# Four query sets of a group's first iteration formed together, and the group loop written out

### What does this kernel compute?

```python
slots = layernorm(x)
k, v = rmsnorm(ctx) @ Wk.T, rmsnorm(ctx) @ Wv.T
for _ in range(3):
    q = rmsnorm(slots) @ Wq.T
    attn = softmax(q @ k.T / sqrt(128), axis=slots)
    attn = attn / (attn.sum(tokens) + eps)
    slots = gru_cell(attn @ v, slots)
x = x + slots
probs = softmax(layernorm(x) @ router.T); keep the two largest of 8
x = x + sum over experts e: weight_e * (gelu(layernorm(x) @ w1[e].T) @ w2[e].T)
```

### Which lines change?

Two things are done together. The hardware loops go: every group is written out with constants (`for i in range(NPAIR): body(i, i < NPAIR - 1)` on each engine). And the four query sets of the first iteration are made at once, at the place where set 0 alone was made; `queries_at` gives a set only from m = 4 on. The sums of squares then use `ycols` as scratch and four columns of PSUM bank `gru_ps[:, 0]`, the four query blocks fill `gru_ps[:, 1]`, the scaled rows go to `normed`, and the four turned blocks fill `gru_ps[:, 0]`. Semaphores that counted one per set count four.

```diff
-            return m if rest == 0 and m < GSTEPS else None
+            return m if rest == 0 and NG <= m < GSTEPS else None
...
+            def first_queries(i):
+                wait(pe, h_squared, nth(i, GSTEPS, NG))
+                for m in range(NG):
+                    pe.matmul(gru_ps[0:GW, 0, m:m + 1], ycols[:, m * GW:(m + 1) * GW], ones[:, 0:1], start=True, stop=True)
+                for m in range(NG):
+                    mm = pe.matmul(gru_ps[0:GW, 1, m * D:(m + 1) * D], h[:, m, :], wqk[:, :], start=True, stop=True)
+                mm.then_inc(q_mm, NG)
+            def turn_first_q(i):
+                wait(pe, q_ready, nth(i, GSTEPS, NG))
+                for m in range(NG):
+                    mm = pe.transpose(gru_ps[:, 0, m * GW:(m + 1) * GW], normed[:, m, :], ident[0:GW, 0:GW])
+                mm.then_inc(q_turned, NG)
...
                     if more and n == QUERIES_AT:
-                        queries(i + 1, 0)
+                        first_queries(i + 1)
                     if more and n == TURN_Q_AT:
-                        turn_q(i + 1, 0)
+                        turn_first_q(i + 1)
...
-            with pe.Fori(0, NPAIR - 1) as i:
-                body(i, True)
-            body(NPAIR - 1, False)
+            for i in range(NPAIR):
+                body(i, i < NPAIR - 1)
...
+            def first_square_h(i):
+                nc.scalar.activation(ycols[:, :], hflat, ACT.Square).then_inc(h_squared, NG)
+            def first_sum_of_squares(i):
+                wait(act, q_mm, nth(i, GSTEPS, NG))
+                nc.scalar.activation(first_ms[:, :], gru_ps[0:GW, 0, 0:NG], ACT.Identity, bias=h_eps[:, :], scale=1.0)\
+                    .then_inc(h_ms_ready, NG)
+            def scale_first_q(i):
+                wait(act, h_rstd_ready, nth(i, GSTEPS, NG))
+                for m in range(NG):
+                    ins = nc.scalar.activation(normed[:, m, :], gru_ps[0:GW, 1, m * D:(m + 1) * D], ACT.Copy,
+                                               scale=first_rstd[:, m:m + 1])
+                ins.then_inc(q_ready, NG)
+            def first_qk_hi(i):
+                wait(act, q_turned, nth(i, GSTEPS, NG))
+                nc.scalar.activation(qk[:, :, HI, :], gru_ps[:, 0, 0:PW].rearrange("p (g w) -> p g w", g=NG), ACT.Copy,
+                                     scale=key_scale[:, :]).then_inc(qk_hi_ready, NG)
...
+            def first_rstd_h(i):
+                wait(pool, h_ms_ready, nth(i, GSTEPS, NG))
+                nc.gpsimd.tensor_tensor(first_rstd[:, :], first_ms[:, :], mhalf[0:GW, 0:NG], ALU.pow)\
+                    .then_inc(h_rstd_ready, NG)
...
+            def first_qk_lo(i):
+                wait(dve, qk_hi_ready, nth(i, GSTEPS, NG))
+                nc.vector.scalar_tensor_tensor(out=qk[:, :, LO, :],
+                                               in0=gru_ps[:, 0, 0:PW].rearrange("p (g w) -> p g w", g=NG),
+                                               scalar=key_scale[:, :], in1=qk[:, :, HI, :],
+                                               op0=ALU.mult, op1=ALU.subtract).then_inc(qk_ready, NG)
```

More of the change, by code:

```diff
@@ L282, in load_ctx @@
                 r = b % RAW
-                src = ctx[batch_of(j, b):batch_of(j, b) + 1] if isinstance(j, int) else ctx[bass.ds(batch_of(j, b), 1)]
-                src = src.rearrange("o (p c) d -> p (o c) d", c=CHUNKS)
+                src = ctx[batch_of(j, b):batch_of(j, b) + 1].rearrange("o (p c) d -> p (o c) d", c=CHUNKS)
                 if b >= RAW:
                     wait(sp, rows_ready, nth(j, PAIR, b - RAW + 1))
-                elif not (isinstance(j, int) and j == 0):
+                elif j > 0:
                     wait(sp, rows_ready, nth(j, PAIR, b + RAW * (raw_uses(b) - 1) + 1 - PAIR))
@@ L518, in _ @@
                 if k == 3:
-                    queries(0, 0)
+                    first_queries(0)
                 if k == 6:
-                    turn_q(0, 0)
+                    turn_first_q(0)
             pe.wait_ge(wtile_copied, 2 * WTILES)
@@ L552, in body @@
                 mm.then_inc(logits_ready, 1)
-                if not isinstance(i, int) or i == 0:
+                if i == 0:
                     pe.wait_ge(wtile_copied, 2 * WTILES)
@@ L644, in _ @@
                 if k == 2:
-                    square_h(0, 0)
+                    wait(act, cols_ready, nth(0, LN_PER, 1))
+                    first_square_h(0)
                 if k == 3:
-                    sum_of_squares(0, 0)
+                    first_sum_of_squares(0)
                 if k == 5:
-                    scale_q(0, 0)
+                    scale_first_q(0)
                 if k == 6:
-                    qk_hi(0, 0)
+                    first_qk_hi(0)
             def body(i, more):
@@ L735, in body @@
                         copy_turned(i + 1, PAIR - 1, t)
-            with act.Fori(0, NPAIR - 1) as i:
-                body(i, True)
-            body(NPAIR - 1, False)
+            for i in range(NPAIR):
+                body(i, i < NPAIR - 1)
         @block.gpsimd
@@ L823, in body @@
                         if e == EXPERTS - 2:
-                            rstd_h(i + 1, 0)
+                            first_rstd_h(i + 1)
                         if e == 3:
                             rstd_rows(nth(i + 1, LNT_PER, RT))
-            with pool.Fori(0, NPAIR - 1) as i:
-                body(i, True)
-            body(NPAIR - 1, False)
+            for i in range(NPAIR):
+                body(i, i < NPAIR - 1)
         @block.vector
@@ L940, in _ @@
                 if k == 7:
[L941 removed]
+                    first_qk_lo(0)
             def wide(a):
@@ L1080, in body @@
                         if n == TURN_Q_AT + 4:
-                            qk_lo(i + 1, 0)
-            with dve.Fori(0, NPAIR - 1) as i:
-                body(i, True)
-            body(NPAIR - 1, False)
+                            first_qk_lo(i + 1)
+            for i in range(NPAIR):
+                body(i, i < NPAIR - 1)
 _INS = ['x', 'ctx_1024', 'L0_xattn_Wq', 'L0_xattn_Wk', 'L0_xattn_Wv', 'L0_xattn_gru_wih', 'L0_xattn_gru_whh',
```

20 lines of the change are left out of this document (9 added, 11 removed).

### Where does the old version spend its time?

The page is one execution under the profiler, slowest core; times in us unless marked ns, Lnnn a source line. Parts: engine busy times, 40 slices in busy tenths (PEclk is TensorE's granted clock), DMA queues, the critical chain, the costliest instruction groups (busy, mean ns, idle before and its releaser), DMA issues.

```text
span 857.9 us, 31055 instructions
## 1 busy us (share of the span) xinstructions
PE 662.3 (77%) x12876; PEld 571.3 (67%) x12876; DVE 685.1 (80%) x1406; ACT 526.1 (61%) x1048; POOL 529.2 (62%) x446
## 2 busy tenths in 40 slices
PE   2656899958676499985767569998676859998697
PEld 1545899845555499984556569997364659998476
DVE  5786899977986499996979559998697869999476
ACT  3664566648676256664858436666576755666375
POOL 5973787884574177878465237888565717787300
PEclk9767799988998599998989869999698989999799
DMA  8754000001310400000221130000031100000000
GB/s 176 182 146 134 3 4 3 4 12 42 102 41 2 122 3 4 3 4 11 74 72 38 38 85 4 3 5 3 12 108 37 38 12 3 5 3 3 2 2 12
DMA packets 15456, 33.45 MB, mean 39 GB/s; under 512 B 1411, under 2 KB 10259, under 8 KB 15307
## 3 DMA queue, kind: packets, MB, share of 16 engines
q1 hardware_dynamic: 15307, 31.36, 14.0%
HBM read 30.29 MB, written 0.92 MB: 36 GB/s over the span
## 4 chain that ended last, share of the span: by engine, by line
issue 31%; PE 25%; POOL 20%; DVE 18%; ACT 4%; DMA 2%; SPq 1%; POOLq 0%; ACTq 0%; DVEq 0%
POOL ctx_raw L755 8%; POOL ctx_rstd L753 7%; PE score_ps L418 5%; PE upd_ps L431 5%; DVE soft L1016 4%; DVE score_ps L992 3%; PE upd_ps L436 3%; PE score_ps L478 3%; PE score_ps L465 2%; DVE top L985 2%; PE gru_ps L399 2%; PE gru_ps L400 2%; DVE qk L890 1%; POOL attn L807 1%; DMA soft<-in_L_ffn_w_dram 1%
## 5 line engine op out<-in xcount | busy, mean ns | idle before, releaser
L807 POOL TENSOR_TENSOR attn<-soft,attn 125x672 f16<-125x672 f32 x96 | 140.6, 1464 | 29.5 <-ACT attn L674 28.6
L478 PEld LDWEIGHTS score_ps<-w_t,hidden 128*128 128x128 f16 x1536 | 103.6, 104 | 59.4 <-DVE hidden L1052 37.3
L813 POOL TENSOR_TENSOR soft<-soft,rden 125x672 f32<-125x672 f32 x96 | 126.0, 1312 | 24.3 <-DVE rden L1010 24.3
L478 PE MATMUL score_ps<-w_t,hidden 128*128 128x128 f16 x1536 | 116.8, 231 | 28.9 <-DVE hidden L1052 28.9
L1052 DVE TENSOR_TENSOR hidden<-hid,hidden 128x448 f16<-128x448 f32 x128 | 99.4, 785 | 48.2 <-ACT hidden L702 47.6
L418 PE MATMUL score_ps<-qk,ctx_cols 128*128 128x56 f16 x3456 | 113.5, 192 | 10.5 <-DVE qk L890 5.6
L755 POOL TENSOR_TENSOR ctx_raw<-ctx_raw,ctx_rstd 125x1536 f32<-125x1536 f32 x32 | 116.9, 3652 | 2.5
L418 PEld LDWEIGHTS score_ps<-qk,ctx_cols 128*128 128x128 f16 x3456 | 106.4, 99 | 12.6 <-issue 9.8
L985 DVE TENSOR_REDUCE top<-score_ps 125x12 f32<-125x672 f32 x96 | 81.9, 853 | 38.7 <-PE score_ps L418 33.6
L431 PE MATMUL upd_ps<-attn,ctx_rows 126*128 126x56 f16 x3456 | 108.1, 189 | 3.3 <-POOL attn L807 3.0
L465 PE MATMUL score_ps<-ycols,w_t 128*128 128x448 f16 x384 | 105.4, 393 | 5.1 <-ACT hid L707 5.1
(11 more groups left out here) (127 smaller groups left out, 1220.1 us busy)
## 6 DMA issues: line engine op xcount, KB each, us to landing
ctx_raw<-in_ctx_dram SPq DMA_DIRECT2D x32, 672.0 KB
soft<-in_L_ffn_w_dram SPq DMA_DIRECT2D x16, 256.0 KB, 5.0
ctx_raw<-in_ctx_dram SPq DMA_DIRECT2D x32, 78.0 KB
x_in<-in_x_dram SPq DMA_DIRECT2D x4, 224.0 KB, 2.7
out_dram<-acc SPq DMA_DIRECT2D x4, 224.0 KB, 3.2
soft<-in_L_xattn_gru_wih_dram SPq DMA_DIRECT2D x1, 192.0 KB, 3.6
soft<-in_L_xattn_gru_whh_dram SPq DMA_DIRECT2D x1, 192.0 KB, 3.8
ctx_rows<-hidden SPq DMA_DIRECT2D x1, 144.0 KB
```

Source lines behind the costliest of these rows:

```text
L478: mm = pe.matmul(score_ps[:, 2 + e % 2, t * D:(t + 1) * D], hidden[:, n % HRING, hp, t * ROWS:t * ROWS + D], w2_t[:, wp, e, c * D:(c + 1) ...
L807: nc.gpsimd.tensor_tensor(attn[0:TP, s % 3, LO], soft[0:TP, s % 4], attn[0:TP, s % 3, HI], ALU.subtract).then_inc(attn_ready, 1)
L813: nc.gpsimd.tensor_tensor(a, a, rden[0:TP, s % 2].unsqueeze(2).to_broadcast([TP, CHUNKS, SLOTS]), ALU.mult).then_inc(soft_ready, 1)
```

### How long did it take before?

| | |
|---|---|
| median of 3 runs | 862.6 us |
| the profiled execution | 859.8 us |
| span of its instructions | 857.9 us |
| busy share of the span | PE 77%, PEld 67%, DVE 80%, ACT 61%, POOL 62% |
| mean granted TensorE clock | 0.894 of full speed |
| instructions | 31055 |

### Did it help?

Faster: a run takes 3.9% less time than it did.

The changed kernel took 831.2 us (median of 4 runs, 826.99 to 836.23); the kernel before took 863.89 beside it (862.13 to 869.9). The ratio is 0.9612, 95% interval 0.9538 to 0.9686: 3.9% faster. The forecast was 833 us with a range of 822 to 845, so the time came out as forecast. Most terms of its sum did not, and their misses cancel in part.

The account below looks back on a forecast made before the run. The query chain through four engines was taken to bound the early rounds, with loop jumps adding stops. Savings of 30.5 and 1.0 us less 1.6 lost gave 29.9 off the 862.6 us median: 833 us predicted, range 822 to 845.

Parts of the forecast that it names:

- What bounds the early rounds: Attention's first rounds: query chain now; afterwards softmax through POOL and ACT, then PE, 13.8 to 17.3 us, 14.8 taken.
- The saving of 30.5: Four groups' stretches from first scores' end to first `inv_sum`, 89.7 to 59.2 us: loop 18.1, query chain 12.4.
- The loop's stops: Start of groups 2 and 3: PE's unexplained waits, 3.92 and 2.11 us in group 3, read as the jump's price.
- The forecast's fifth case: Rival "Slower than before", whole kernel: written-out code makes engines stop, 14 stops use up the saving; chance 0.03.
- 0.4 us in the prologue: Prologue: the added query work, mostly hidden behind existing waits, costs 0.4 us, one of four such places.
- 0.4 us in each FFN stage: Three FFN stages: added query work mostly hidden by waits for POOL and DVE; 1.6 us lost with the prologue.
- the bounded side effect: FFN stages: DVE's later context work shifts POOL's scaling, 2.6 us either way each; 0, ends -7.7 to +7.7.
- within 1 us of before: Sign expected in the profile after: the length of the FFN stages stays within 1 us of before.
- 1.0 us in round 5: Round 5 of each group: set 3's last product leaves DVE, saving 1.0 us in all (0 to 1.3).
- early rounds unchanged: Rival, early rounds: POOL and ACT chain with slow PE replaces query waits, only loop stops go; 845 us, chance 0.13.
- FFN stage pays: Rival, three FFN stages: DVE's context split falls behind POOL's scaling, 2.75 us each; 841 us, chance 0.12.
- Better all round: Rival, whole kernel: full clock (13.8 us stretch) and alignment in favour by half its bound; 825 us, chance 0.12.

Follow-up runs that it names:

- experiment 6: Experiment 4's kernel with the next group's first three context reads issued after steps 9, 13 and 17: 823.31 us, ratio 0.9517.
- experiment 1: Kernel before the change with only its hardware loops written out, query sets made where they were: 847.41 us, ratio 0.9772.
- experiment 5: Kernel before, loops kept, the next group's first three context reads issued after steps 9, 13 and 17 instead of at the group's head: 858.35 us, ratio 0.9915.
- after: The changed kernel, loops written out and four query sets made at once: 831.2 us, ratio 0.9612; its profiled execution took 832.53 us.
- experiment 4: Changed kernel plus 16, 40 and 48 unused matmuls on PE behind the scores of steps 1, 2 and 3: 832.05 us, ratio 0.9613.
- Experiment 3: Changed kernel with the prologue's query products moved from round 3 to 5, turns from 6 to 8, other engines' parts accordingly: 826.26 us, ratio 0.9546.
- experiment 8: Experiment 3's kernel with POOL's scaling of contexts 2, 3, 6 and 7 waiting for DVE's split of the context in front: 837.0 us, ratio 0.9703.
- experiment 7: Experiment 3's kernel with the FFN stage's four query products made one at a time in four PE slots: 825.94 us, ratio 0.9556.

### Why was the prediction right, and where its terms were not?

- *The sum:* the span fell by 27.5 us where 29.9 was said. The misses are larger than that and cancel: the stretches saved 3.4 less, the prologue cost 3.2 more and round 5 gave 0.8 less, while the FFN stages came out 4.5 better and the end of the attention stages 0.5. The early rounds were understood; that the time came within 2 us of the forecast is partly luck.
- *What bounds the early rounds:* right at the clocks that the kernel met. With the query chain and the jumps gone, the layout of the softmax through POOL and ACT held to a tenth up to the first update, at 7.74 (said 7.8). Behind it PE at the lower clock is what DVE waits for: stretch 15.04 to 15.16 in three groups (said 14.8). At the full clock the layout had PE as the bound, 13.8; there it is DVE, with 13.25 (experiment 6). A piece more at the lower clock and a shorter stretch at the full one cancel in part.
- *The saving of 30.5:* 27.1. Of the 3.4 missing, 2.5 are the third group alone (17.28 for 14.8), the rest the three others with 0.2 to 0.4 each. The third group's excess is the stop of 0.76 us and the lower clock behind it. By experiment 1 the split into loop and queries (18.1 and 12.4) is 14.7 and 12.4 in the stretches (89.7 to 75.0 to 62.6). The loop's half was mis-sized, because the fourth group's 17.9 was taken for all: a written-out group with the old queries costs 18.3 to 18.6, and the first one 19.6, so that the first group, which no jump had slowed, saves nothing by the loop.
- *The loop's stops:* right that the jump causes them, but they are two things. The one behind the jump (3.9) is the jump's own. The other (2.1 to 2.6) goes when either the jump or the reads' block goes (experiments 1 and 5). Written-out code meets stops of its kind beside the reads: 0.76 in after, 2.22 and 2.88 in experiment 4. The forecast's fifth case, stops in written-out code, which was said not to happen, so exists, once in this profile and not 14 times.
- *0.4 us in the prologue:* 3.6. This step failed. Its covers were read in the FFN stage and carried over to the prologue, where ACT comes to the products at once and waits for them: 2.76 us at the lower clock of this profile, 1.2 to 1.4 at the full clock (a prologue 1.3 to 2.0 us longer). Experiment 3 takes the term away by moving the work.
- *0.4 us in each FFN stage, and the bounded side effect:* the stages came out 3.3 us shorter in all where 1.2 longer was said, inside the bound of 7.7. Nearly all of it is one stage, which is 3.0 shorter, so the sign "within 1 us of before" is missed there. That the order of DVE and POOL would decide it is not shown: forcing it made the stages longer. The forecast priced the products at the full clock, and in five profiles the length goes with that clock; the cause stays open.
- *1.0 us in round 5:* 0.2 in all four groups' full rounds together. Too small to tell from nothing.
- The rival "early rounds unchanged" (stretches of 17.6) has fallen in three groups, and the third has another cause; "FFN stage pays" has fallen. "Better all round" is not after, but what experiment 6 reaches by the full clock. In the chances, 0.01 of the last case's 0.03 goes to "same", which leaves 0.02 for slower and 0.97 for faster; 0.03 and 0.96 stand there.

### What carries over to other kernels?

A loop's jump is priced best from the same stretch with and without it, and its price depends on what the engines would have waited for anyway: 7.6 and 8.0 us here beside the old query chain, 8.4 and 10.4 without it. Work that is hidden in one stage has to be given its cover anew in every other stage where the same code stands. And large reads that are issued all at once at the head of a stage are worth spacing: beside them PE's instructions came late, and spacing brought 7 to 9 us in experiments 5 and 6.

### What did the runs show of the hardware that was not expected?

- While reads fill the DMA engines, instruction packets come late: none passed for 8 us in after (reads at 101% of 16 engines), and one that followed its forerunner by 3.7 us without the reads followed by 8.1 with them (experiments 6 and 4). PE stopped for 0.5 to 2.9 us in four of the six written-out kernels with such reads (after and experiments 3, 4 and 8; not 1 and 7). With the reads spaced, none of five profiles has such a stop beside the jump's own.
- The same work at the same place of the program met both clocks within one execution: eight products took 1.11 us in some FFN stages and 2.03 in others. In five profiles the stages with the slower ones are 1.7 to 3.6 us longer.
